# ScalarE forms the sum of tokens and normalised rows ahead of the neighborhood attention

## The diff under test

`turned_norm` is written anew for its one call. VectorE no longer adds; its rows (L1019 before) stay. GpSimd forms three more columns a group beside `rstd`: `less_mean` = -mean, `shift` = -mean * rstd, and `gain` = rstd + 1. ScalarE forms H * gain + shift in place, tile by tile, which is H + (H - mean) * rstd: four activations a group, ahead of its two copies. The order of VectorE stays: statistics of g+1, rows of g. VectorE's `bn_aggr` now waits for GpSimd's `shift` of two groups earlier, GpSimd's `shift` for ScalarE's sums of two groups earlier, and ScalarE's sums for the group's rows, gain and shift. The hardware loops are gone: all 16 groups are written out on every engine.

```diff
-def turned_norm(nc, name, H, idn, xT, add=False, twice=False, gamma_beta=None, store_to=None):
+def turned_norm(nc, name, H, idn, xT):
...
-                def add_rows(g, src):
-                    dst = H[:, bass.ds(g * TT, TT), :]
-                    dve.tensor_tensor(dst, dst, src, ALU.add).then_inc(added, 1)
...
-                def rows_of(g, half):
-                    level = levels - 1
-                    dve.wait_ge(pow_done[level], g + 1)
-
-                    dve.wait_ge(turned_done, g)
...
-                    if add:
-                        dve.wait_ge(rows_done, g * TT + TT)
-                        add_rows(g, rows[:, half, :, :])
...
+                def statistics(g):
+                    half = g % 2
                     for k in range(TT):
...
+                        dve.bn_stats(stats[:, half, k, :], H[:, g * TT + k, :]).then_inc(steps, 1)
+                    dve.wait_ge(steps, g * (2 * TT) + TT)
+                    if g >= 2:
+                        dve.wait_ge(shift_done, g - 1)
                     for k in range(TT):
...
+                        dve.bn_aggr(mean_var[:, half, k, :], stats[:, half, k, :]).then_inc(steps, 1)
+                    dve.wait_ge(steps, g * (2 * TT) + 2 * TT)
+                    dve.tensor_scalar(var[:, half, :], mean_var[:, half, :, 1], EPS, None, ALU.add).then_inc(var_done, 1)
+
+                def scale(g):
+                    half = g % 2
+                    dve.wait_ge(pow_done, g + 1)
+                    if g >= 2:
+                        dve.wait_ge(turned_done, g - 1)
                     for k in range(TT):
...
+                        dve.tensor_scalar(rows[:, half, k, :], H[:, g * TT + k, :], mean_var[:, half, k, 0:1], rstd[:, half, k:k + 1],
+                                          ALU.subtract, ALU.mult).then_inc(rows_done, 1)
+
+                statistics(0)
+                for g in range(GROUPS):
+                    if g + 1 < GROUPS:
+                        statistics(g + 1)
+                    scale(g)
 
             @block.gpsimd
             def _(pool):
...
                 pool.memset(power[:, :], -0.5).then_inc(power_set, 1)
                 pool.wait_ge(power_set, 1)
...
+                for g in range(GROUPS):
+                    half = g % 2
+                    pool.wait_ge(var_done, g + 1)
+                    if g >= 2:
+                        pool.wait_ge(rows_done, (g - 1) * TT)
+                    pool.tensor_tensor(rstd[:, half, :], var[:, half, :], power[:, :], ALU.pow).then_inc(pow_done, 1)
+                    pool.wait_ge(shift_done, g)
+                    pool.tensor_scalar(less_mean[:, :], mean_var[:, half, :, 0], -1.0, None, ALU.mult).then_inc(less_done, 1)
+                    pool.wait_ge(pow_done, g + 1)
+                    pool.wait_ge(less_done, g + 1)
+                    if g >= 2:
+                        pool.wait_ge(added, (g - 1) * TT)
+                    pool.tensor_tensor(shift[:, half, :], less_mean[:, :], rstd[:, half, :], ALU.mult).then_inc(shift_done, 1)
+                    pool.tensor_scalar(gain[:, half, :], rstd[:, half, :], 1.0, None, ALU.add).then_inc(gain_done, 1)
 
             @block.tensor
             def _(pe):
...
+                for g in range(GROUPS):
+                    half = g % 2
+                    pe.wait_ge(rows_done, g * TT + TT)
+                    if g >= 2:
+                        pe.wait_ge(copied, (g - 1) * 2)
...
             @block.scalar
             def _(act):
...
+                def copy(g):
+                    act.wait_ge(turned_done, g + 1)
+                    for c in range(2):
+                        act.activation(xT[:, c, g * SEQ:g * SEQ + SEQ], turned[:, g % 2, c, :], ACT.Copy).then_inc(copied, 1)
+
+                for g in range(GROUPS):
+                    half = g % 2
+                    act.wait_ge(rows_done, g * TT + TT)
+                    act.wait_ge(gain_done, g + 1)
+                    act.wait_ge(shift_done, g + 1)
+                    for k in range(TT):
+                        row = H[:, g * TT + k, :]
+                        act.activation(row, row, ACT.Identity, bias=shift[:, half, k:k + 1], scale=gain[:, half, k:k + 1]).then_inc(added, 1)
+                    copy(g)
```

More of the change, by code:

```diff
@@ L944, in is_number @@
     return isinstance(x, int) and x == value
-def turned_norm(nc, name, H, idn, xT, add=False, twice=False, gamma_beta=None, store_to=None):
-    levels = 2 if twice else 1
+def turned_norm(nc, name, H, idn, xT):
     with ExitStack() as part:
         pt = Store(nc, part, name)
[L954 to L957, removed]
+        stats = pt.sb("stats", [P, 2, TT, 6])
+        mean_var = pt.sb("mean_var", [P, 2, TT, 2])
+        var = pt.sb("var", [P, 2, TT])
+        rstd = pt.sb("rstd", [P, 2, TT])
+        less_mean = pt.sb("less_mean", [P, TT])
+        gain = pt.sb("gain", [P, 2, TT])
+        shift = pt.sb("shift", [P, 2, TT])
@@ L958, in turned_norm @@
         power = pt.sb("power", [P, TT])
-        once = pt.sb("once", [P, 2, TT, D]) if twice else None
         rows = pt.sb("rows", [P, 2, TT, D])
         turned = pt.ps("turned", [C2, 2, 2, SEQ])
[L962 to L966, removed]
@@ L967, in turned_norm @@
-        turned_done, copied, added = pt.sem("turned_done"), pt.sem("copied"), pt.sem("added")
[L968 to L996, removed]
+        steps, var_done, pow_done, gain_done = pt.sem("steps"), pt.sem("var_done"), pt.sem("pow_done"), pt.sem("gain_done")
@@ L1001, in _ @@
             def _(dve):
[L1002 to L1012, removed]
-                    for k in range(TT):
-                        dve.bn_aggr(mean_var[:, level, half, k, :], stats[:, level, half, k, :]).then_inc(steps[level], 1)
-                    dve.wait_ge(steps[level], g * (2 * TT) + 2 * TT)
-                    dve.tensor_scalar(var[:, level, half, :], mean_var[:, level, half, :, 1], EPS, None, ALU.add).then_inc(var_done[level], 1)
@@ L1060, in _ @@
                 pool.wait_ge(power_set, 1)
-                turns(pool, lambda level, g, half, step: power_of(level, g, half) if step else None,
-                      lambda g, half: None, lambda g, half: None)
+                for g in range(GROUPS):
[12 more added lines that the diff above has]
+                    pool.tensor_scalar(gain[:, half, :], rstd[:, half, :], 1.0, None, ALU.add).then_inc(gain_done, 1)
@@ L1064, in _ @@
             @block.tensor
             def _(pe):
[L1067 to L1078, removed]
+                for g in range(GROUPS):
[5 more added lines that the diff above has]
+                        for k in range(TT):
+                            last = pe.transpose(turned[:, half, c, P * k:P * k + P], rows[:, half, k, C2 * c:C2 * c + C2], idn[:, :])
+                    last.then_inc(turned_done, 1)
```

22 lines of the change are left out of this document (2 added, 20 removed).

## The computation

```python
h = L0_tok(x)                        # 8192 rows of 192
h = h + L0_attn(layernorm(h))        # this case: what leads into L0_attn

def layernorm(x):                    # no gain, no shift
    m, v = mean(x), var(x)           # over the 192 values of a row
    return (x - m) / sqrt(v + 1e-5)

def L0_attn(x):
    xs = x @ fc1_w.T + fc1_b         # 192 -> 96, then two more small products
    ...                              # gelu, attention, projections
    return x + xs                    # x is the normalised row
```

## Baseline

| | us |
|---|---|
| median of 3 runs | 4828.72 (4823.44 to 4838.06) |
| the profiled execution, its own time | 4832.13 |
| its span, first to last instruction | 4830.3 |
| of this the block of `turned_norm` | 2206.4 to 2273.0 |

### Its profile

The page is one execution under the profiler, slowest core; times in us unless marked ns, Lnnn a source line. Parts: engine busy times, 40 slices in busy tenths (PEclk is TensorE's granted clock), DMA queues, the critical chain, the costliest instruction groups (busy, mean ns, idle before and its releaser), DMA issues. The chain is left out here.

```text
span 4830.3 us, 75042 instructions
## 1 busy us (share of the span) xinstructions
PE 4085.4 (85%) x21194; PEld 2131.2 (44%) x21194; DVE 2837.1 (59%) x5008; ACT 2157.3 (45%) x4552; POOL 1106.3 (23%) x1378
## 2 busy tenths in 40 slices
PE   4769999997599999884888869979999878999992
PEld 3323333333223333342266646634444465777772
DVE  3978888836888888546144433257778766111114
ACT  2536666634456666532166622145556530222220
POOL 5730000004700000002022210012222141444440
PEclk8879999998789999995599989989999958999996
DMA  7642222203622222000001110054444212555566
GB/s 87 175 130 79 76 76 77 71 0 91 183 74 78 76 77 79 27 0 7 2 3 49 26 36 0 3 101 81 87 81 84 54 59 68 166 166 168 169 169 190
DMA packets 464509, 389.62 MB, mean 81 GB/s; under 512 B 67453, under 2 KB 420912, under 8 KB 464368
## 3 DMA queue, kind: packets, MB, share of 16 engines
q1 hardware_dynamic: 439024, 346.98, 27.3%
q0 software_dynamic: 16896, 34.63, 3.5%
q10 hardware_dynamic: 8448, 6.29, 0.4%
HBM read 282.70 MB, written 103.83 MB: 80 GB/s over the span
## 5 line engine op out<-in xcount | busy, mean ns | idle before, releaser
L798 DVE TENSOR_REDUCE att_neg_max<-att_s_ps 128x1 f32<-128x512 f32 x1536 | 995.7, 686 | 197.4 <-PE att_s_ps L612 190.5
L740 ACT ACTIVATE att_probs<-att_st_ps 128x1024 f32<-128x1024 f32 x768 | 749.9, 1016 | 406.8 <-PE att_st_ps L675 406.8
L612 PE MATMUL att_s_ps<-main_H 96*128 96x512 bf16 x1536 | 556.2, 395 | 100.4 <-DVE att_neg_max L798 61.8
L675 PE MATMUL att_st_ps<-main_H 99*128 99x512 bf16 x1536 | 460.4, 382 | 14.0 <-issue 6.6
L656 PE MATMUL att_o_ps<-att_probs,att_v_sb 128*32 128x512 f32 x3072 | 410.9, 607 | 1.4 <-ACT att_probs L740 1.4
L612 PEld LDWEIGHTS att_s_ps<-main_H 96*128 96x128 bf16 x1536 | 132.9, 97 | 613.9 <-DVE att_neg_max L798 507.7
L773 POOL CAST att_max_parts<-att_neg_max 128x16 bf16<-128x16 f32 x96 | 19.0, 198 | 1216.0 <-DVE att_neg_max L798 1216.0
L2750 PE MATMUL slots_out_ps<-slots_w,slots_hid 128*128 128x192 f32 x1728 | 292.7, 326 | 0.0
L2809 DVE TENSOR_SCALAR slots_xT<-slots_turned_ps,slots_affine 128x256 f32<-128x256 f32 x144 | 71.7, 540 | 373.6 <-PE slots_turned_ps L2723 373.6
L2750 PEld LDWEIGHTS slots_out_ps<-slots_w,slots_hid 128*128 128x128 f32 x1728 | 279.1, 190 | 0.3 <-issue 0.3
L915 PE MATMUL dense_out_ps<-dense_staged,tok_wf 128*128 128x512 f32 x576 | 251.4, 599 | 16.0 <-ACT dense_staged L902 16.0
(11 more groups left out here) (319 smaller groups left out, 7258.5 us busy)
## 6 DMA issues: line engine op xcount, KB each, us to landing
slots_w<-in_L_ffn_w_dram SPq DMA_DIRECT2D x72, 576.0 KB, 4.2
main_H<-q_parts SPq DMA_DIRECT2D x576, 64.0 KB, 2.2
main_H<-k_parts SPq DMA_DIRECT2D x576, 64.0 KB, 2.2
sets_v_rep<-v_rows SPq DMA_DIRECT2D x256, 128.0 KB, 4.6
slots_w<-in_L_ffn_w_dram SPq DMA_DIRECT2D x72, 384.0 KB, 4.3
v_rows<-proj_v_sb SPq DMA_DIRECT2D x96, 256.0 KB, 3.2
att_v_sb<-v_rows SPq DMA_DIRECT2D x96, 256.0 KB, 2.9
q_parts<-main_H SPq DMA_DIRECT2D x96, 192.0 KB, 2.3
```

What stands on the lines that cost most here:

```text
L612: pe.matmul(s_ps[:, m % 2, :], q_sb[0:96, s, h, P * q:P * q + P], k_sb[0:96, s, h, :], start=True, stop=True).then_inc(s_done, 1)
L675: last = pe.matmul(st_ps[:, h, :], k_sb[0:ROWS, s, h, P * t:P * t + P], q_sb[0:ROWS, s, h, :], start=True, stop=True)
L740: act.activation(probs[:, t % 2, 2 * half:2 * half + 2, :], st_ps[:, 2 * half:2 * half + 2, :], ACT.Exp, scale=SCALE).then_inc(exp_done, 1)
L798: dve.tensor_reduce(neg_max[:, s % 2, h, q:q + 1], s_ps[:, m % 2, :], AX.X, ALU.max, negate=True).then_inc(s_read, 1)
```

## A guess before measuring

VectorE was taken to set the pace of the changed block, 66.6 of 4830.3 us. Turns -15.1 and tail +0.7 gave -14.4 us: from a median of 4828.7 to 4814.3 us, range 4805 to 4828.

## Timing with the edit

The edit hardly moved the run time (-0.4%).

The changed kernel takes 4811.5 us (median of 8, 4807.1 to 4817.3), the kernel before 4832.3 (median of 8, the three of the table above among them). The ratio is 0.996, interval 0.9949 to 0.9971: 0.4% less, 14 to 25 us. The forecast was 4814.3, within 4805 to 4828. The profiled executions span 4805.3 against 4830.3 us, 25.0 less, more than the 20.8 between the medians.

A forecast was written before the change was run, and what follows sets the result against it.

The forecast's parts named there:

- VectorE bounds the block and its addition is the gain: In the changed block VectorE sets the pace; without its addition, 14 turns take 15.1 us less.
- The turn, 2.92 us: VectorE's time per group, rows to next rows: from 4.00 us to 1.16 + 1.27 + 0.41 + 0.08 = 2.92.
- The first rows don't move: At the block's start, VectorE's first two statistics stay ahead of the first rows; up to 0.1 us less.
- The tail, +0.7: At the block's end, ScalarE's last sums and copies follow group 14's rows by 6.1 us, before 5.43: 0.7 us given back.
- ScalarE's sums are covered by the transposes: ScalarE's four activations a group, 1.86 us, run during PE's 1.94 us of transposes; ScalarE busy 2.76 us a turn, under 2.92.
- Rival A: ScalarE sets the block's pace, its chain 3.14 to 3.3 us a turn: -9.8 us, 4819 us; chance 0.10.
- D: ScalarE's sums cost as much as its 512-column ones or collide with VectorE: turn near 4.0, no gain, 4829; chance 0.06.
- GpSimd costs nothing: GpSimd's power and three columns take some 2.0 of 2.92 us a turn, with nothing they feed near: no cost.
- Rival C: GpSimd becomes the block's bound at 4.86 us a turn, the kernel slower: +12.7 us, 4841 us; chance 0.05.
- The clock stays at 0.50: From the block's end, the granted clock is the same as before.
- Rival B: A rival about the granted clock, counted under faster and outside the range; its size isn't given; chance 0.03.
- From the block's end on every row moves by the same amount: Behind the block, every row of the kernel before comes earlier by the block's 14.4 us.

The follow-up runs named there:

- e1: Changed kernel, loops written out, but the addition left on VectorE, without ScalarE's sums and GpSimd's extra columns: 4828.2 us, ratio 0.9986 to the kernel before.
- e2: Kernel before with its hardware loops kept, the addition moved to ScalarE and three columns to GpSimd: 4813.9 us, ratio 0.9963.
- e3: Changed kernel with the sum left out of the computation, GpSimd forming only the power: 4810.5 us, ratio 0.9960 to the kernel before.
- e6: Changed kernel with one VectorE semaphore increment put back between the wait for statistics and the aggregation: block 51.94 us, 1.6 more than the changed kernel.
- e4: Changed kernel with a fifth ScalarE activation a group, into a spare tile: block 55.13 us, 4.8 more than the changed kernel.
- e5: Changed kernel with VectorE also adding each group's rows to themselves into a spare tile: turn 3.83 us, block 64.05 us.

## Afterwards

### Why the prediction was right, and where it wasn't

- **VectorE bounds the block and its addition is the gain**: right, shown by e1 and e2 and by e3, in which the sums' removal brings nothing in steady state.
- **The turn, 2.92 us**: measured 2.83, and 14 turns, one of them with the pause, in 39.95 us, 16.0 less and not 15.1. The term that was mis-sized is statistics to aggregation. I had the choice between 1.16 of the unrolled twin and 1.27 of the loop and took the longer, since two waits follow each other here. The second wait costs nothing (1.17 with it and, in e1, without it); the idle increment that the kernel before had there did (e6).
- **The first rows don't move** (up to 0.1 us less): wrong by 0.5 us. They start 3.32 us after the first statistics, before 3.93: each of the two aggregations ahead of them comes 0.12 earlier without its increment, the second statistics start 0.08 behind the first's epsilon in place of 0.32, and the rows 0.08 behind the second's in place of 0.20.
- **The tail, +0.7**: measured 5.81 against 5.43, +0.4. PE starts 0.05 behind the rows and not 0.14, and the copies of group 14 start 2.03 behind them and not 2.20. And my sum went on from the end of these copies (1.08), where the sums start 0.97 behind the copies' start. The block's sum is -0.6 - 16.0 + 0.4 = -16.25, against -14.4 forecast.
- **ScalarE's sums are covered by the transposes**: right, 1.85 us a group. Rival A didn't come, and e4 shows how near it is; nor did D.
- **GpSimd costs nothing**: right; its columns took 0.24, 0.20 and 0.23 in steady state. Rival C was priced by long operations beside the old addition; e5 brought that addition back and got 0.68 for one of three. On the rule of the Trainium skill (GPSIMD Engine Reference, 8. Key points) that the two engines contend for their SBUF interfaces, e5 agrees for the instruction with two inputs; beside VectorE's rows the power took 1.12, hardly more than its least, 1.01, so the 1.25 us that I drew from it didn't come. Whether the rows run in the two-port mode that the prediction names no run here shows. (The 1.07 of the prediction is a median of sixteen powers; the earlier trace rows doesn't tell which of them ran beside rows.)
- **The clock stays at 0.50**: right. PE was busy 28.0 of 44 us with transposes and the granted clock didn't move, nor in the next block, whose length is the same to 0.1 us. Rival B didn't come. The Trainium skill, TensorE: Matmul & The Clock Gate, Part 4: PE-mode transpose, has it that transposes don't count as activity for the clock. The trace agrees, but it doesn't show that this is the reason: the next block's matmuls, which are no transposes, keep PE busy 40.0 of 40 us at 0.50 as well, before and after.
- **From the block's end on every row moves by the same amount**: this step failed. The neighborhood attention was 2.7 us shorter and the attention over sets 3.7, and the whole part behind the block 8.9 in one pair of executions and 4.8 in the other. Written out, I had priced the loops at zero for their fetching, up to 1 us either way, and looked inside the block only. The runs show that a few instructions more or less in an engine's list go with changes of up to 4 us, one way or the other, in each of two later stages. It was luck of sign that they added to the gain; in e1 the part behind the block was as long as before. The medians fell by 20.8 us where 14.4 were forecast: 1.85 of the difference is the block, and the other 4.5 are not made in it. The forecast time missed by 2.8 only since the kernel before had a median of 4828.7 in its first three runs and 4832.3 in eight.

### What to carry to other kernels

Price an addition that moves to another engine by the turn that the next-slowest engine will have: here the gain of 1.17 us a turn left ScalarE 0.1 us of room, and 0.44 more on it made it the pace. Look for idle semaphore instructions behind a late wait: one cost 0.11 us a turn. And when a change of a fraction of a per cent is to be judged, compare the changed block itself between its own first and last instruction (it repeated to 0.1 us here), since a change in the number of instructions can move loops far away: here the part behind the block varied between 2548.4 and 2557.4 us.

### What was not expected of the hardware

- One idle instruction in an engine's list changed the time of a hardware loop in a later stage by 0.08 us a pass (12.22 to 12.14 us). Two executions of the kernel before have the long pass; the kernels with 1 and with 4 instructions more, and every other one tried, have the short one.
- A semaphore increment between a wait and an aggregation on VectorE costs 0.11 us (1.28 against 1.17), while a second wait, long satisfied, costs nothing (1.17 with it in the changed kernel, 1.17 without it in e1).
- GpSimd's operation on 128x4 values that falls beside VectorE's two-input addition ends with that addition (0.68 in place of 0.20), and one that started just ahead of it isn't stretched (0.24).
